# A recommender tower on eight cores: loads in two steps, first-layer parts spread over more sets, shorter idle steps between gathers

**Profile.** The page is one execution under the profiler, slowest core; times in us unless marked ns, Lnnn a source line. Parts: engine busy times, 40 slices in busy tenths (PEclk is TensorE's granted clock), DMA queues, the critical chain, the costliest instruction groups (busy, mean ns, idle before and its releaser), DMA issues.

```text
span 114.5 us, 2802 instructions; the slowest of 8 cores (112.6 to 114.5 us)
## 1 busy us (share of the span) xinstructions
PE 99.2 (87%) x1062; PEld 52.4 (46%) x1062; DVE 83.7 (73%) x97; ACT 37.4 (33%) x55; POOL 76.0 (66%) x99
## 2 busy tenths in 40 slices
PE   2968993999899999999889989958899499899991
PEld 2632671655445443444344544414456265445860
DVE  3169998299999997868888687868872987763510
ACT  2239991980879932111121101010201112001510
POOL 1376456889898989888988988898899802200000
PEclk9999999999999999999999999999999999999999
DMA  0598994010016699999300001001100000000000
GB/s 13 152 275 197 321 354 134 8 20 6 13 19 160 101 250 284 276 329 363 84 17 11 6 11 17 6 11 11 11 12 11 0 6 0 0 0 0 0 6 0
DMA packets 4908, 10.01 MB, mean 87 GB/s; under 512 B 1804, under 2 KB 2716, under 8 KB 4768
## 3 DMA queue, kind: packets, MB, share of 16 engines
q1 hardware_dynamic: 3184, 9.02, 26.2%
q0 software_dynamic: 1536, 0.79, 5.1%
q10 hardware_dynamic: 176, 0.03, 0.2%
HBM read 9.83 MB, written 0.00 MB: 86 GB/s over the span
## 4 chain that ended last, share of the span: by engine, by line
POOL 49%; PE 28%; issue 11%; DMA 5%; DVE 4%; ACT 0%; POOLq 0%; DVEq 0%; ACTq 0%; SPq 0%
POOL rows L511 32%; POOL idle_to L509 17%; PE aux_ps L707 5%; PE t_ps L707 4%; PE z_ps L759 4%; PE t_ps L734 4%; DMA first_ids_sb<-in_first_ids 3%; PE t_ps L847 3%; PE t_ps L783 3%; DVE prod L648 2%; DMA rows<-in_tables,row_of 2%; PE aux_ps L776 2%; PE t_ps L730 1%; PE t_ps L795 1%; PE aux_ps L783 1%
## 5 line engine op out<-in xcount | busy, mean ns | idle before, releaser
L648 DVE TENSOR_TENSOR prod<-t_ps,et 128x1024 f32<-128x1024 f32 x50 | 58.9, 1219 | 13.3 <-PE t_ps L734 12.1
L511 POOL DMA_INDIRECT rows<-in_tables,row_of x48 | 48.7, 1014 | 15.2 <-issue 7.2
L734 PE MATMUL t_ps<-et,w 32*128 32x256 f32 x360 | 26.5, 402 | 5.5 <-DVE prod L648 4.8
L734 PEld LDWEIGHTS t_ps<-et,w 32*128 32x128 f32 x360 | 16.4, 184 | 16.3 <-issue 16.0
L509 POOL TENSOR_TENSOR idle_to<-idle 128x160 f32<-128x160 f32 x38 | 21.1, 556 | 0.7
L624 DVE TENSOR_SCALAR onehot<-hot_ids_sb,numbers_sb 128x1024 f32<-128x1024 int16 (+1 forms) x25 | 17.7, 766 | 0.2 <-issue 0.2
L753 PE MATMUL z_ps<-prod,pick_sb 128*32 128x512 f32 x128 | 17.3, 603 | 0.0
L707 PE MATMUL aux_ps<-onehot,hot_rows 128*32 128x256 f32 x212 | 14.4, 381 | 0.7 <-ACT onehot L560 0.6
L554 ACT ACTIVATE onehot<-hot_ids_sb,numbers_sb 128x1024 f32<-128x1024 int16 x11 | 12.5, 1139 | 0.6 <-PE aux_ps L707 0.6
L776 PE MATMUL aux_ps<-z,w_sb 128*128 128x256 f32 x40 | 12.4, 415 | 0.0
L568 ACT ACTIVATE h_part<-aux_ps 128x256 f32<-128x256 f32 x8 | 3.1, 384 | 27.9 <-PE aux_ps L776 27.9
(11 more groups left out here) (45 smaller groups left out, 47.4 us busy)
## 6 DMA issues: line engine op xcount, KB each, us to landing
w_sb<-in_w SPq DMA_DIRECT2D x1, 1536.0 KB
hot_rows<-in_hot SPq DMA_DIRECT2D x2, 640.0 KB
hot_rows<-in_hot SPq DMA_DIRECT2D x2, 512.0 KB
rows<-in_tables,row_of POOLq DMA_INDIRECT x48
w<-in_pairs SPq DMA_DIRECT2D x1, 704.0 KB
w<-in_pairs SPq DMA_DIRECT2D x2, 320.0 KB
w<-in_pairs SPq DMA_DIRECT2D x1, 576.0 KB
hot_ids_sb<-in_hot_ids SPq DMA_DIRECT2D x2, 256.0 KB
```

The lines of the kernel that those rows point to most:

```text
L511: nc.gpsimd.indirect_dma_start(rows[:, c, j, :], None, x["tables"], bass.IndirectOffsetOnAxis(ap=row_of[:, c, j:j + 1], axis=0),).then_inc ...
L648: nc.vector.tensor_tensor(prod[:, g % PROD_SLOTS].rearrange("p (b h) n -> p b (h n)", h=size), t_ps[g % T_SLOTS][:, :, :].rearrange("p b ( ...
L734: last = nc.tensor.matmul(to, w[from_, at, :], et[from_, chunk[1], :], start=True, stop=True, tile_position=(n * DIM, 0))
```

**Starting point.**

- time, median of 3 runs: 117.08 us (116.82 to 117.79)
- the profiled execution: 116.43 us, span 114.5 us on its slowest core
- spans of the eight cores: 112.6 to 114.5 us
- TensorE matmul busy: 99.2 us, 87%
- VectorE busy: 83.7 us, 73%
- GpSimd busy: 76.0 us, 66%
- chain that ended last: GpSimd 49%, TensorE 28%, issue 11%, DMA 5%, VectorE 4%
- granted TensorE clock: 0.999 on that core
- DMA rate from 40 to 55 us: 265, 285 and 339 GB/s in its three stretches of 5 us

**Reference program.**

```python
e = jnp.stack([tbl_0[ids[:, 0]], ..., tbl_39[ids[:, 39]]], axis=1)   # (2048, 40, 32)
_I_IDX, _J_IDX = np.triu_indices(40, k=1)                            # 780 pairs of fields
z = jnp.einsum('bke,kef,bkf->bk', e[:, _I_IDX], W, e[:, _J_IDX])     # W (780, 32, 32)
h = jnp.concatenate([z, dense_ctx], axis=1)                          # 780 + 16
h = jnp.maximum(h @ W_top1 + b_top1, 0.0)                            # 512
h = jnp.maximum(h @ W_top2 + b_top2, 0.0)                            # 256
y = h @ W_top3                                                       # 1
```

**Change tried.** The tuple of sets at which part products are made becomes, for parts two and three, one product a set as far as it goes. The held-back loads are cut in two: the pair weights of stages 3, 4 and 5 and the first block of first-layer weights still wait for the second gathered chunk (gathers 8 to 15), while the rest (the other first-layer weights, 1536 KB, the last two stages of pair weights and the second layer) waits for the third (gathers 16 to 23). The idle steps ahead of gathers 10 to 15 add 80 columns instead of 160; those from 16 on stay at 160.

```diff
 PART_AT = (((6,), (7,), (8,), (9,)),
-           ((11, 11), (12, 12), (13, 14), (15, 16)),
-           ((19, 19), (20, 20), (21, 21), (22, 22)))
+           ((11, 12), (13, 14), (15, 16), (17, 18)),
+           ((19, 19), (20, 20), (21, 22), (23, 24)))
...
 IDLE_SLOTS = 10
 IDLE_COLUMNS = 160
+COMPARED_UNTIL = 16
+IDLE_COLUMNS_BESIDE = 80
...
             load_w(4)
+            load_w(5)
+
+            sp.wait_ge(gathered[2], 16 * BLOCKS)
             sp.dma_start(w1[:, EARLY_BLOCKS:, :], x["w1"][:, EARLY_BLOCKS:, :]).then_inc(w1_loaded[1], 16)
-            for st in range(5, len(STAGE_ENDS)):
+            for st in range(6, len(STAGE_ENDS)):
                 load_w(st)
...
-                        nc.gpsimd.tensor_tensor(idle_to[:, n % IDLE_SLOTS], idle[:, 0], idle[:, 1],
+                        cols = slice(0, IDLE_COLUMNS_BESIDE if i < COMPARED_UNTIL else IDLE_COLUMNS)
+                        nc.gpsimd.tensor_tensor(idle_to[:, n % IDLE_SLOTS, cols], idle[:, 0, cols], idle[:, 1, cols],
                                                 ALU.add).then_inc(idled, 1)
```

**Predicted.** The pace of GpSimd's 48 gathers was taken to set the end, with some 26 us of dependent work behind the last wait. Gains of 1.1 + 0.2 = 1.3 us took 117.08 to 115.8 us, range 114.9 to 117.0.

**Outcome.** New time over old: 1.0177, so slower.

The changed kernel took 119.29 us (median of 4 executions, 119.02 to 121.01) against 117.28 us for the kernel before (4 executions, 116.82 to 117.79): ratio 1.0177, 95% interval 1.0119 to 1.0235. It is slower by about 2 us, where 1.3 us less was forecast. The profiled execution took 119.49 us.

The account below looks back on a forecast made before the run.

Parts of the forecast that it names:

- six shorter idle steps, so every later gather moves ahead by 1.1 us: GpSimd, gathers 10 to 15: six steps with 80 columns less save 0.8 to 1.6 us, taken as 1.1.
- do VectorE and TensorE follow?: Sets 17 and 18 get a part each, some 0.3 us a set, eating into but not using up 2.05 us of waiting.
- the fourth chunk meets the burst of loads, but has slack behind it: Split loads, 3.3 MB moved to about 48 to 59 us: fourth chunk's delay is absorbed by waits of 1.00 and 2.05 us.
- three waits of VectorE in the second half: VectorE stands still for gathered chunks: 0.37 us at 53.05, 1.00 us at 75.32 and 2.05 us at 88.68.
- The way to the other side: Burst holds the fourth chunk back over 4 us, more than its slack: about 118 us; slower by over 1% given 0.06.
- The step on the third chunk: With the loads split, the third gathered chunk lands sooner, worth only its 0.37 us and nothing at the end.
- The step on the parts: Behind the last chunk: sets 21 and 22 give back 0.43 us each, set 24 adds 0.6 us; net gain 0.2 us.

**Why the prediction was wrong.**

**The main cause.** The change was slower by 2 us (119.29 against 117.28 us, ratio 1.0177, 1.0119 to 1.0235) because two of its three parts each cost that much or more by themselves. With the loads in two steps alone the ratio was 1.0179 (1.0076 to 1.0283). With the shorter idle steps alone the kernel took 119.73 us against 116.41, and each of its four executions (117.61 to 120.39) was above all seven of the kernel before (116.10 to 117.39). The third part, the part products over more sets, was a gain: ratio 0.9924 alone. The shorter idle steps cost time because they set off a falter of TensorE, that is a stretch in which its instructions come in small lots with pauses between them; the loads cost time because they held back the fourth gathered chunk. The two losses don't add up: a core that falters comes later to that chunk and waits less for it, and the slowest core counts. In the profiled execution of the whole change it was the falter that set the time: core 7 took 117.6 us and the other seven 110.7 to 113.6.

**The step "six shorter idle steps, so every later gather moves ahead by 1.1 us" was right for the steps and not for every core.** A step of 80 columns took 0.36 to 0.37 us instead of 0.53 to 0.54, six times 0.17, so 1.0 us, within the 0.8 to 1.6 us forecast. On cores 0 to 3, without a falter, the last gather started at 82.5 to 83.2 us, against 84.3 to 86.2 us over the eight cores before. On core 7, which set the time, it started at 84.58 us instead of 84.60.

**The step "do VectorE and TensorE follow?" failed.** It was answered from the part products alone, on the silent assumption that GpSimd's gathers and TensorE don't touch each other. They do. With gathers 1.5 us apart beside the lookups, TensorE on the cores of one die got through its instructions in lots of about four pairs of weight load and matmul every 0.78 us; on core 7, 76 matmul records in the ten microseconds from 24 us instead of 132, at a granted clock of 1.00. That shortening or dropping the steps does it is shown by four sizes of the six steps, each beside the kernel before on its own chip. With no steps (gathers 1.21 us apart) the kernel took 131.21 us against 117.06, with 80 columns 119.73 against 116.41. With 120 columns (about 1.6 us apart) it took 116.65 against 117.06, so there no loss was left. The kernel before, with 160 columns, has its gathers 1.67 us apart. With the six short steps put ahead of gathers 16 to 21 instead, the lots appeared at 39.5 to 44.1 us in the one execution that was traced, some 8 us after the first of those gathers. The idle steps looked like waste in the profile: 21.1 us of additions that nobody reads, on the longest engine of the chain. Part of them was the price for TensorE's rate.

**The step "the fourth chunk meets the burst of loads, but has slack behind it" failed in size.** The burst, the second load step, was put at 48 to 59 us; on the slowest core with loads and parts alone it began at 49.2 and held on past 60 us, until the last gathers of that chunk were out. The chunk was turned 4.95 us after its last gather's issue ended, against 1.5 us before, at 65.55 instead of 61.91 us. That is 3.6 us against a slack of 1.00 and 2.05 us. In front of it there was none: the prediction counted three waits of VectorE in the second half and passed over a fourth, 0.30 us at this very chunk, so any delay of the chunk went straight through. And it came with a cost that was not in the sum at all: after 4.54 us without work TensorE's granted clock was 0.65 of 2.4 GHz from 68 to 72 us, and one "t" and one "z" step took 2.09 and 1.67 us instead of 1.15 and 1.06, another 1.6 us. The delay used up the slack and left 1.5 us at the end, 116.0 against 114.5 us.

By the Trainium skill, "TensorE: Matmul & The Clock Gate", section "What's actually happening", the low clock is the default and activity releases it. The trace agrees, with 0.65 behind a wait of 4.54 us and 1.00 on the core of the kernel before, which had no such wait. By the Trainium skill, "DMA: Bandwidth & Descriptors", section "Issuing engines are not separate DMA queues", transfers started by different engines interleave on the same DMA engines. The trace agrees, with 4.95 us from issue to turn under load and 1.5 us without.

**The way to the other side had been named.** The prediction's rival was that the burst holds the fourth chunk back by over 4 us, for a time of about 118 us. That is in the main what the loads alone did: their chunk was turned 3.4 us later than before on the slowest core (65.31 against 61.91 us), and they took 118.79 us. The rival had no term for the lower clock, so its 118 us came near by less delay and one more cost. It was given far too little weight, 0.06 for all that is slower by over 1%, since the burst's end was a single estimate taken from the best DMA rates of the table, and on the 8 cores the latest one counts. On cores where the third chunk's gathers ended late the burst began late as well (46.5 to 49.2 us over the eight cores with loads and parts alone), so this spread goes into the metric.

**The step on the third chunk was right.** It was to land sooner and to be worth only its 0.37 us of waiting. In the changed kernel no core waited for it.

**The step on the parts had the right direction, and its size was under the measured one.** 0.2 us were forecast; the parts alone gave 0.8% (0.2 to 1.3%), that is 0.9 us. The sets behind the last chunk followed at 2.70 us with one product and at 3.13 with two, the 0.43 us of the sum, and the whole stretch behind the last chunk was 0.40 us shorter on the same core, 20.84 instead of 21.24 us. The rest, if it is more than spread, was not traced.

**What stays open.** Why close gathers slow TensorE's instructions is not shown: no semaphore is waited for between the lots, the DMA engines are at 0.12 of their time, and the falter outlasts the close gathers, by more than 10 us where there were no steps. Whether it is the distance between gathers or the share of GpSimd's time that they take is not separated either. Nor is it shown why it takes the cores of one die and leaves the other's alone, which gained (109.4 to 109.8 us in the trace without steps); the longest core was on the same die in all executions of such a kernel on one chip. Lots are not tied to short steps alone: with loads and parts changed and 160 columns throughout, one core had two of them, at 22.8 and 23.55 us. And the kernel before took 122 to 128 us in three of 13 executions on one chip, at a granted clock of 0.85 to 0.97 on the longest cores; no trace of such an execution was kept, so it is not known whether it holds lots too. No kernel was run in which gathers were close and nothing was looked up.

**What to carry to other kernels.**

An instruction whose result nobody reads may still be pacing something: before it is shortened, try the extreme (none at all), which here cost 14 us and would have told at once. A transfer that is held back until one gather has landed is moved into the next gather's time; it needs room up to its end on the slowest core, counted from the latest landing and at the lower rates seen (232 to 270 GB/s here, where 285 to 339 had been taken). And where a change makes TensorE wait longer, add what a lower granted clock may take from the steps behind it: here 1.6 us behind a wait of 4.54 us.

**What the runs showed of the hardware that was not expected.**

- Indirect DMAs of GpSimd 1.21 to 1.5 us apart went with TensorE instructions in lots of about four load and matmul pairs each 0.75 to 0.78 us (one or two pairs for part of the time at 1.21 us), where sixteen pairs take about 1.1 us otherwise. At 1.5 us the granted clock read 1.00 and the modelled busy time hardly moved (9.15 against 9.44 us of 10); at 1.21 us the clock fell to 0.50 as well, from 28 to 44 us on one core.
- It struck one die in an execution, die 1 in the first profile, die 0 in later ones, with single cores at 117 to 128 us beside a die at 109.4 to 112.5 us.
- The effect is steep: 131.2 us at 1.21 us between the gathers and 119.7 at 1.5, but 116.65 at about 1.6, no more than the 116.4 to 117.7 us at 1.67.
